# Expert tiles with two pairs of answer banks, taken by VectorE one step later

### What is the reference?

```python
probs = jax.nn.softmax(logits, axis=-1)
rw, re = jax.lax.top_k(probs, TOP_K)             # TOP_K = 2 of 8 experts
rw = rw / jnp.maximum(rw.sum(-1, keepdims=True), 1e-12)
combine = jnp.zeros((N, E), tokens.dtype).at[jnp.arange(N)[:, None], re].set(rw)
out = tokens
for e in range(E):
    h = jax.nn.gelu(tokens @ w1[e] + b1[e], approximate=False)
    y = h @ w2[e] + b2[e]
    out = out + combine[:, e:e + 1] * y
```

### What does the change do?

The answers of a tile go to one of two pairs of PSUM banks in turn. VectorE empties them in the step after the one in which TensorE writes them (a new lag T), and the mixing and the scatter (Z) come one step later too. The residual `zz` has six slots. The load of first weights into a slot waits for the new, later event of the tile that held the slot, because VectorE reads `b2s` of that slot as it empties the banks.

```diff
-        RING, WS = 8, 4
+        RING, WS, ZS = 8, 4, 6
...
-        zz = eb("zz", [P, WS, KT, C])
+        zz = eb("zz", [P, ZS, KT, C])
...
-        LAG.update(L=-3, X=-2, H=0, Y=1, Z=2)
+        LAG.update(L=-3, X=-2, H=0, Y=1, T=2, Z=3)
...
-        xT_bank, h_bank, y_bank = m_bank[0:2], m_bank[2:4], s_bank
+        xT_bank, h_bank, y_bank = m_bank[0:2], m_bank[2:4], (s_bank, (t_bank, o_bank))
         def tiles_loop(eng, n, body):
-            for off in range(-3, n + 2):
+            for off in range(-3, n + 3):
...                                                        # SyncE, loads of w1hs, w1ls, b1s, b2s
                     if at_ >= WS:
-                        user = Iteration(None, at_ - WS + LAG["Y"], NJ)
-                        alone(eng, (h_full[1].sem, h_full[1].count(user.before(), "Hf1")),
-                              (hid_ready[1].sem, hid_ready[1].count(user.before(), "Hg1")),
-                              (y_taken[1].sem, y_taken[1].count(user, "Yt1")))
+                        first_user = Iteration(None, at_ - WS + LAG["H"], NJ)
+                        last_user = Iteration(None, at_ - WS + LAG["T"], NJ)
+                        alone(eng, (h_full[1].sem, h_full[1].count(first_user, "Hf1")),
+                              (hid_ready[1].sem, hid_ready[1].count(first_user, "Hg1")),
+                              (y_taken[1].sem, y_taken[1].count(last_user, "Tt1")))
...                                                        # TensorE, second
-                y_taken[half].wait_before(eng, it, f"Yt{half}")
+                y_taken[half].wait(eng, it.before(), f"Tt{half}")
...
-                            last = eng.matmul(y_bank[half][:, k * C:(k + 1) * C], hx[:, par, f, ts], rhs,
+                            last = eng.matmul(y_bank[par][half][:, k * C:(k + 1) * C], hx[:, par, f, ts], rhs,
...                                                        # VectorE
-                    y_taken[1].wait(eng, it.before(), "Yt1")
+                    y_taken[1].wait(eng, it.before(), "Tt1")
...
-                if it.runs("Y"):
-                    slot = it.block("Y") % YB
-                    at_ = it.block("Y")
+                if it.runs("T"):
+                    slot = it.block("T") % YB
+                    at_ = it.block("T")
...
-                        y_full[half].wait(eng, it, f"Yf{half}")
+                        y_full[half].wait(eng, it.before(), f"Yf{half}")
                         eng.tensor_tensor(yy[:, slot, 2 * half:2 * half + 2, :],
-                                          y_bank[half][:, :].rearrange("p (k c) -> p k c", k=2),
+                                          y_bank[at_ % 2][half][:, :].rearrange("p (k c) -> p k c", k=2),
```

More of the change, by code:

```diff
@@ L1573, in hybrid @@
         y_full = [sig(f"y_full{i}", f"Yf{i}") for i in range(2)]
-        y_taken = [sig(f"y_taken{i}", f"Yt{i}") for i in range(2)]
+        y_taken = [sig(f"y_taken{i}", f"Tt{i}") for i in range(2)]
         w_here = [sem(f"w_here{i}") for i in range(WS)]
@@ L1735, in body @@
                     at_ = it.block("X")
-                    if at_ >= WS:
-                        user = Iteration(None, at_ - WS + LAG["Z"], NJ)
+                    if at_ >= ZS:
+                        user = Iteration(None, at_ - ZS + LAG["Z"], NJ)
                         y_mixed.wait(eng, user, "Zm")
@@ L1740, in body @@
                         row = xin[:, at_ % XIN, k, :]
-                        last = eng.activation(zz[:, at_ % WS, k, :], row[:, 0:C], ACT.Identity, bias=row[:, C + 5:C + 6],
+                        last = eng.activation(zz[:, at_ % ZS, k, :], row[:, 0:C], ACT.Identity, bias=row[:, C + 5:C + 6],
                                               scale=row[:, C + 4:C + 5])
@@ L1751, in body @@
                     at_ = it.block("Z")
-                    z_ready.wait(eng, it.before().before().before().before(), "Xz")
-                    y_taken[1].wait(eng, it.before(), "Yt1")
+                    z_ready.wait(eng, Iteration(None, at_ + LAG["X"], NJ), "Xz")
+                    y_taken[1].wait(eng, it.before(), "Tt1")
                     for k in range(KT):
                         row = yy[:, at_ % YB, k, :]
-                        last = eng.scalar_tensor_tensor(row, row, pick[:, at_ % RING, k:k + 1], zz[:, at_ % WS, k, :],
+                        last = eng.scalar_tensor_tensor(row, row, pick[:, at_ % RING, k:k + 1], zz[:, at_ % ZS, k, :],
                                                         ALU.mult, ALU.add)
```

### What did one profiled run look like?

One profiled execution on the slowest core, in us unless ns is written; L12 is line 12 of the kernel. 1 busy time (PEld: TensorE's weight loads), 2 busy tenths in 40 slices (PEclk: granted clock), 3 DMA queues, 4 the chain that ended last, 5 costly groups with the idle time before them and its releaser, 6 DMA issues. The chain is left out here.

```text
span 1472.3 us, 28850 instructions
## 1 busy us (share of the span) xinstructions
PE 1293.6 (88%) x8512; PEld 1134.9 (77%) x8512; DVE 1122.8 (76%) x3878; ACT 986.7 (67%) x2090; POOL 747.3 (51%) x963
## 2 busy tenths in 40 slices
PE   3899999999999999999997449999999999993434
PEld 3788888888888888888886339999999999993333
DVE  5578878888888787877877729999999999983322
ACT  1777677777777676777765438888888888871223
POOL 3115656556566665565655615665565565663000
PEclk9999999999999999999999569999999999996556
DMA  8622525353442222222111378888888888856998
GB/s 276 203 79 78 153 77 153 91 139 112 119 122 83 73 71 74 70 78 70 56 45 45 103 242 270 266 272 268 261 272 274 261 267 271 271 197 259 417 402 334
DMA packets 148216, 264.00 MB, mean 179 GB/s; under 512 B 52576, under 2 KB 74720, under 8 KB 143840
## 3 DMA queue, kind: packets, MB, share of 16 engines
q1 hardware_dynamic: 113312, 171.63, 37.2%
q0 software_dynamic: 25920, 71.60, 13.8%
q10 hardware_dynamic: 8832, 18.93, 3.5%
HBM read 128.39 MB, written 100.68 MB: 156 GB/s over the span
## 5 line engine op out<-in xcount | busy, mean ns | idle before, releaser
L1640 POOL DMA_INDIRECT answers<-yy,dest_i x284 | 277.6, 977 | 206.1 <-DVE yy L1756 133.9
L1492 POOL DMA_INDIRECT sent<-tn,slot_s x256 | 276.4, 1080 | 147.3 <-issue 79.2
L1690 PE MATMUL s_bank<-band,hh 128*128 x568 | 164.8, 290 | 0.6 <-DVE yy L1791 0.6
L1690 PE MATMUL s_bank<-band,hl 128*128 x568 | 158.8, 280 | 0.0
L1690 PE MATMUL s_bank<-w_s,hh 128*128 x568 | 158.7, 279 | 0.0
L1721 ACT ACTIVATE hid<-m_bank,b1s 128x512 f32<-128x512 f32 x142 | 97.8, 690 | 80.2 <-PE m_bank L1673 49.6
L1741 ACT ACTIVATE zz<-xin 128x256 f32<-128x256 f32 x284 | 147.4, 601 | 0.0
L735 PE MATMUL m_bank<-wvo,band 128*128 128x258 f32 x792 | 133.4, 304 | 13.2 <-DVE band L1296 10.9
L767 PE MATMUL o_bank<-vv,at 128*128 128x256 f32 x512 | 143.0, 403 | 1.3 <-DVE tt L1206 0.7
L1469 POOL TENSOR_TENSOR rs<-ve,halves 128x4 f32<-128x4 f32 x64 | 64.9, 1019 | 151.1 <-DVE ve L1158 151.1
L735 PEld LDWEIGHTS m_bank<-wvo,band 128*128 128x128 f32 x792 | 107.2, 192 | 29.4 <-issue 27.7
(11 more groups left out here) (209 smaller groups left out, 3640.6 us busy)
## 6 DMA issues: line engine op xcount, KB each, us to landing
xin<-sent SPq DMA_DIRECT2D x71, 524.0 KB, 4.5
got<-answers SPq DMA_DIRECT2D x32, 1024.0 KB, 9.3
w1hs<-rT SPq DMA_DIRECT2D x71, 256.0 KB
w1ls<-w_s SPq DMA_DIRECT2D x71, 256.0 KB
xs<-in_x SPq DMA_DIRECT2D x32, 512.0 KB, 5.0
raw<-in_x SPq DMA_DIRECT2D x32, 512.0 KB
out_x<-fin ACTq DMA_DIRECT2D x32, 512.0 KB, 10.5
b2s<-in_b SPq DMA_DIRECT2D x71, 128.0 KB
```

Source lines behind the costliest of these rows:

```text
L1492: eng.indirect_dma_start(sent, bass.IndirectOffsetOnAxis(slot_s[:, par, j, k:k + 1], 0), tn[:, par, k, :], None).then_inc(scattered[par], 16)
L1640: eng.indirect_dma_start(answers, bass.IndirectOffsetOnAxis(dest_i[:, at_ % RING, k:k + 1], 0), yy[:, slot, k, :], None).then_inc(rows_out ...
L1690: last = eng.matmul(y_bank[half][:, k * C:(k + 1) * C], hx[:, par, f, ts], rhs, start=(n == 0), stop=(n == 3 * CC - 1))
```

### How fast was the old version?

| | us |
|---|---|
| median of 3 runs (lowest to highest) | 1471.53 (1467.13 to 1475.66) |
| the profiled execution's own time | 1474.04 |
| its span in the profile | 1472.3 |
| TensorE busy in the span | 1293.6 |
| VectorE busy | 1122.8 |
| ScalarE busy | 986.7 |
| GpSimd busy | 747.3 |

### What did the forecast say?

TensorE was taken to bound the stage of the tiles, at 6.44 us a step. The sum was 1471.5 + 5 (drain) + 10 (wait for loads), about 1486 us, with a range of 1472 to 1512 us.

### Faster or slower?

| | before | after |
|---|---|---|
| median (lowest to highest), us | 1471.8 (1467.02 to 1477.62), 10 runs | 1518.01 (1513.55 to 1525.57), 10 runs |
| the profiled execution's own time, us | 1474.04 | 1525.06 |
| its span, us | 1472.3 | 1523.3 |
| first matmul of the first weights, us of the span | 870.34 | 873.03 |
| last matmul of the second weights | 1329.59 | 1376.78 |

What follows compares the result with a forecast made beforehand.

Steps and rivals of the forecast that it cites:

- both mechanisms: At the stage of the tiles: four more scatters at its end, about 5 us, and weight loads waiting a step later, 10 us.
- The second pair of banks: Stage of the tiles: takes nothing off the path, as TensorE never waits for VectorE's emptying in the steady state.
- The drain: End of the tiles' stage: one more tile still to be scattered by GpSimd, four scatters, about 5 us.
- The wait for the loads: Step starts: b2s lands late, TensorE waits some 0.3 us every two steps, about 0.14 a step, 10 us over 71 tiles.
- The way to the other side: Weights land in time, drain hides behind third stage's first loads, TensorE's first and last tile waits vanish: about 1470 us.

### Why the prediction missed the size and had the mechanism

The measured 1518.0 us lie above the forecast range of 1472 to 1512 around 1486. The direction and both mechanisms were right; the cost of one of them was forecast at about a quarter of what it was.

**The main cause.** The changed kernel is slower because the loads of weights and biases wait for VectorE's emptying one step later, and the last of them then lands after TensorE is ready for the step. This wait put alone into the kernel before costs 3.0% (1517.1 us against 1476.6); the changed kernel with its loads waiting for the old event, through a fifth slot for the second bias `b2s`, takes 0.3% more than the kernel before. From its first to its last expert matmul TensorE took 459.3 us before, 503.8 with the change, 502.3 with the later wait alone, 459.2 with two pairs of banks, the later emptying and the old wait.

**The second pair of banks removes nothing.** Forecast, because TensorE was busy for the whole steady stretch and VectorE had emptied the banks 1.4 us into a step that doesn't touch them until its 21st matmul. It was so: with the old wait the stage takes as long as before, to 0.1 us.

**The drain, 5 us more.** Forecast as one more tile, four scatters at 1.26 us. The distance from TensorE's last expert matmul to the last scatter went from 9.03 to 14.08 us. The forecast had read 1.26 us as the pitch of the last sixteen scatters; from 1318.87 to 1338.62 they are 1.32 us apart on the mean, and 1.26 holds for the last few, which changes the term by 0.2 us. Nothing of the 5 us hid behind the third stage: in the two traces its first sum comes 7.5 and 7.6 us after the last scatter's issue. The kernel with the old wait keeps the longer drain alone (14.05 us), and its time agrees (ratio 1.0032, 1.0008 to 1.0056).

**The wait for the loads, forecast as about 0.14 us a step, was 0.63.** This is the step that failed. The chain spans two steps: TensorE starts a step, VectorE ends it by the emptying 7.9 us later, SyncE issues four loads, and TensorE starts the next step but one. The sum for it was 10.1 us up to the issue of b2s plus an estimated 3.1 us until TensorE starts, against 12.9 us for two steps. In the changed kernel two steps took 14.2 us on the mean of 62 steps (tiles 8 to 69) and never less than 13.2, so the chain held nearly every pair of steps. Its parts, as means over the same steps:

| | forecast, us | measured, us |
|---|---|---|
| from TensorE's start to the first issue | 8.15 | 8.28 |
| from the first issue to that of b2s | 2.0 | 2.18 |
| from there to TensorE's start | 3.1 | 3.77 |

The largest error is the last part. Where the trace shows the wait, it is a median of 3.64 us (32 starts; 3.06 to 4.94); over all 62 steps, waiting or not, its mean is 3.77, 0.67 over the estimate, which is 24 us of the kernel and would by itself have left the time within the range. The rest, some 11 us, is in the other two parts. Their usual values were right (7.96 us, 0.28 and 1.99 in one steady step, 10.2 together), but in 16 of the 62 steps the four issues took over 2.2 us, up to 3.3. Why they did is open.

The estimate of 3.1 us went down from the 4.5 us of the 524 KB row load because b2s is smaller, with no row that says how much of a landing goes by size. That was the fault in reasoning: 3.1 is about the shortest distance that occurs in the changed kernel (3.01), taken for the usual one. The trace of the kernel before had single small loads at the start of the program, four of 1 KB that landed 2.5 to 3.4 us after their issue and one of 128 KB, the size of b2s, after 4.0. The runs point the same way: with 256 KB fewer in each burst the last load still let TensorE start only 3.52 us after its issue, and with w1ls (256 KB) issued last instead of b2s (128 KB) it was 3.79. The Trainium skill ("DMA: Bandwidth & Descriptors", section "Anatomy of one DMA — SWDGE (gpsimd) path") splits a transfer into a fixed part of about 2.0 us and a part for the bytes at 436 GB/s, a fit for DMAs on GpSimd's path; these loads are issued by SyncE. Carried over to b2s it would be an estimate of 2.3 us, and no wait at all, and 0.3 us more for w1ls. The runs agree that the smaller part goes by the bytes (3.79 against 3.64), but show 3.5 to 3.8 us from issue to TensorE's start, and the measurement decides.

The range was too narrow for the same reason: the margin of this chain is a difference of large terms (12.9 less 10.2 less the landing), so 0.5 us of error in any of them is 18 us of the kernel.

**The way to the other side**, the loads landing in time, the drain hidden and TensorE's small waits gone, did not occur in any part: the wait of 0.6 us at a bank is in the changed kernel too.

### What carries over to other kernels?

Where a consumer is moved a step later, list every buffer that its event frees, not the one alone that the move is for: here the banks gained a step and the weight slots lost one, as a small bias shared their slot and their wait. Follow each freed buffer through wait, issue and landing to its reader, and give a landing what loads of its own size show in the trace (a 128 KB load took 4.0 us here, 1 KB loads 2.5 to 3.4), not a share of a large load's. A queue's lag of one tile costs one tile's work of the slower engine at the end, 5.0 us here, even where the steady state hides it.

### What did the runs show of the hardware that was not expected?

- A load behind three others on SyncE's queue lets its reader start a median of 3.5 to 3.8 us after its issue began, in all four kernels that wait for it (3.64 in the changed one, 3.56 with the later wait alone, 3.79 with w1ls last, 3.52 with half the weights), while the bytes of the burst went from 640 to 384 KB. The spread, 3.1 to 5.1 us over these kernels, is larger than any of these differences. What makes up the time is open: the row load and the scatters beside it were the same in all four.
- Four issues in a row hold SyncE for 2.7 us (1054.56 to 1057.26 in after), about 0.65 us each, and b1s, 1 KB in the profile's list of DMA issues, takes 0.50 us of it like w1hs with its 256 KB.
- TensorE's idle time ahead of the late step, 29.8 us in the changed kernel, is two thirds of the 44.5 us by which its matmuls of the stage took longer; the rest stands as busy time, 474.2 against 458.9 us for the same 3108 matmuls.
